# Small-head attention: which engine copies which turned head, and when the output product is issued

**Trace summary.** How to read it: one execution, slowest core, us unless ns; L and a number is a source line. 1 busy time by engine, 2 the same in 40 slices (tenths; PEclk the granted TensorE clock), 3 DMA queues, 4 the chain that set the end, 5 groups by cost and what they waited for, 6 DMA issues and landing times. The chain is left out here.

```text
span 2217.9 us, 34815 instructions
## 1 busy us (share of the span) xinstructions
PE 1811.9 (82%) x12218; PEld 1317.7 (59%) x12218; DVE 1254.3 (57%) x2525; ACT 796.2 (36%) x1875; POOL 266.8 (12%) x299
## 2 busy tenths in 40 slices
PE   0499999996688592999599999997996697399977
PEld 0255655554565461666488888886664475266654
DVE  3356666666465425667576666666785222456562
ACT  1154444442243130555233343332563121144430
POOL 0000000000000102100032232221210101142210
PEclk9999999998698595999799999998798699599995
DMA  4200000000500112000111111111442310100000
GB/s 147 83 8 8 8 7 7 7 0 5 176 1 0 43 46 58 22 15 9 40 39 55 39 38 52 43 38 26 120 119 81 119 31 30 60 15 15 16 10 17
DMA packets 71456, 91.58 MB, mean 41 GB/s; under 512 B 9579, under 2 KB 61931, under 8 KB 71279
## 3 DMA queue, kind: packets, MB, share of 16 engines
q1 hardware_dynamic: 69710, 82.73, 12.1%
q0 software_dynamic: 1536, 3.67, 0.6%
q10 hardware_dynamic: 96, 3.67, 0.4%
HBM read 83.63 MB, written 10.09 MB: 42 GB/s over the span
## 5 line engine op out<-in xcount | busy, mean ns | idle before, releaser
L1337 DVE TENSOR_REDUCE a_nmax<-ps 112x2 f32<-112x750 f32 x192 | 171.4, 934 | 109.3 <-PE ps L1168 68.4
L1188 PEld LDWEIGHTS ps<-ident,a_probs 112*125 112x125 f32 x1152 | 157.3, 193 | 86.8 <-DVE a_probsT L1329 43.6
L1188 PE MATMUL ps<-ident,a_probs 112*125 112x112 f32 x1152 | 195.1, 292 | 12.7 <-DVE a_probsT L1329 12.7
L1259 ACT ACTIVATE a_probs<-ps,a_nmax 112x375 f32<-112x375 f32 x384 | 188.4, 574 | 10.1 <-DVE a_nmax L1337 9.4
L1676 PE MATMUL ps<-e_x_high,e_w_high 128*114 128x448 f32 (+1 forms) x432 | 160.7, 372 | 24.0 <-DVE e_down_low L1801 14.5
L1677 PE MATMUL ps<-e_x_low,e_w_high 128*114 128x448 f32 (+1 forms) x432 | 159.1, 368 | 0.0
L1678 PE MATMUL ps<-e_x_high,e_w_low 128*114 128x448 f32 (+1 forms) x432 | 159.0, 368 | 0.0
L1329 DVE COPY a_probsT<-ps 125x336 f32<-125x336 f32 x288 | 136.5, 501 | 30.4 <-PE ps L1188 28.1
L222 PE MATMUL ps<-ident,xn 112*128 112x112 f32 x144 | 29.2, 398 | 148.8 <-DVE xn L182 136.8
L1735 ACT ACTIVATE e_sig<-ps 114x448 f32<-114x448 f32 (+1 forms) x108 | 58.6, 542 | 216.2 <-PE ps L1678 216.2
L1775 DVE TENSOR_TENSOR e_gated<-ps,e_sig 114x448 f32<-114x448 f32 (+1 forms) x108 | 67.0, 621 | 106.4 <-ACT e_sig L1735 106.4
(11 more groups left out here) (356 smaller groups left out, 3866.8 us busy)
## 6 DMA issues: line engine op xcount, KB each, us to landing
e_w<-in_L_ffn_W SPq DMA_DIRECT2D x16, 1024.0 KB, 9.8
e_w_loaded<-in_L_ffn_W SPq DMA_DIRECT2D x36, 341.0 KB
e_w<-in_L_ffn_w SPq DMA_DIRECT2D x16, 512.0 KB, 8.4
a_cT<-in_ctxT SPq DMA_DIRECT2D x16, 375.0 KB, 3.0
e_down_loaded<-in_L_ffn_W SPq DMA_DIRECT2D x18, 228.0 KB
sorted_x<-in_zeros ACTq DMA_DIRECT2D x2, 1792.0 KB, 12.1
e_x_tile<-sorted_x SPq DMA_DIRECT2D x14, 256.0 KB, 2.8
sorted_y<-e_o_tile SPq DMA_DIRECT2D x28, 128.0 KB, 1.7
```

Source lines behind the costliest of these rows:

```text
L1188: last = nc.tensor.transpose(ps[0:KT, TURN[at % 2], t * TQ:(t + 1) * TQ], probs[:, at % 8, t * KT:(t + 1) * KT], ident[0:TQ, 0:TQ])
L1259: nc.scalar.activation(probs[:, (4 * i + j) % 8, :], ps[0:TQ, j, 0:CK], ACT.Exp, bias=nmax[:, i % 8, j:j + 1]).then_inc(exped, 1)
L1337: nc.vector.tensor_reduce(nmax[:, i % 8, 2 * pair:2 * pair + 2], ps[0:TQ, 2 * pair:2 * pair + 2, 0:CK], AX.X, ALU.max, negate=True).then_i ...
```

**Old kernel.**

- median of 3 runs: 2216.23 us (2215.17 to 2222.22)
- profiled execution: time, span: 2219.74 us, 2217.9 us
- whole span, busy: PE 1811.9 (82%), DVE 1254.3 (57%), ACT 796.2 (36%), POOL 266.8 (12%)
- linear, 890 to 1068 us: PE 161.73 of 178 us, DVE 121.45, ACT 94.50; granted clock 1.00
- raw, 1549 to 1690 us: PE 125.32 of 141 us, DVE 106.49, ACT 79.28; granted clock 0.91
- rope, 1942 to 2146 us: PE 191.31 of 204 us, DVE 125.06, ACT 95.88; granted clock 1.00

**Task.**

```python
q, k, v = x_norm @ Wq + bq, ctx @ Wk + bk, ctx @ Wv + bv    # layer 2 ("raw") has no projections
# layer 3 ("rope") turns q and k by position and applies the context mask
scores = einsum('bhqd,bhkd->bhqk', q, k) / sqrt(16)         # its own scale in each layer
out = einsum('bhqk,bhkd->bhqd', softmax(scores), v)         # heads side by side
x = x + gate * (out @ Wo + bo)
```

**Change tried.** Heads 0 and 1 of a group are turned one after the other directly behind the scores, and ScalarE copies both; heads 2 and 3 are turned at the end of the step as before, and VectorE copies both. Before, ScalarE copied head 0 alone and VectorE the other three. O moves from the fourth group of the next batch entry to the first group of the one after it (behind the values' product), the projections q, k0, k1 move one group, s1 loses O ahead of it, B comes last of the opening pieces, and the loop has one step more. In the rope call GpSimd takes the key's first half ahead of the query from the second batch entry on.

```diff
--- before.py
+++ after.py
@@ -968,21 +968,21 @@
     linear, rope, raw = [kind == k for k in ("linear", "rope", "raw")]
     HD, G, GROUPS_ALL = 16, 4, 4 * B
     TURN, OUT, PIECE = (4, 5), 6, 7
-    first = {"linear": ["B", "q", "k0", "k1"], "rope": ["B", "q", "k0", "s0", "k1", "s1"], "raw": []}[kind]
-    places = {"linear": {0: (["v01"], [], ["q"]), 1: (["v2"], [], ["k0"]), 2: (["R"], [], ["k1"]), 3: (["H"], ["O"], [])},
-              "rope": {0: (["v01"], [], ["q"]), 1: (["v2"], [], ["k0"]), 2: (["R"], ["s0"], ["k1"]), 3: (["H"], ["O", "s1"], [])},
-              "raw": {0: ([], [], []), 1: ([], [], []), 2: (["R"], [], []), 3: (["H"], ["O"], [])}}[kind]
+    first = {"linear": ["q", "k0", "k1", "B"], "rope": ["q", "k0", "s0", "k1", "s1", "B"], "raw": []}[kind]
+    places = {"linear": {0: (["v01"], ["O"], []), 1: (["v2"], [], ["k0"]), 2: (["R"], [], ["q"]), 3: (["H"], [], ["k1"])},
+              "rope": {0: (["v01"], ["O"], []), 1: (["v2"], [], ["k0"]), 2: (["R"], ["s0"], ["q"]), 3: (["H"], ["s1"], ["k1"])},
+              "raw": {0: ([], ["O"], []), 1: ([], [], []), 2: (["R"], [], []), 3: (["H"], [], [])}}[kind]
 
     def pieces(i, at):
 
         n, out = i // G, []
         for name in places[i % G][at]:
-            m = n - 1 if name in "RHO" else n if name[0] == "v" else n + 1
+            m = n - 2 if name == "O" else n - 1 if name in "RH" else n if name[0] == "v" else n + 1
             if 0 <= m < B:
                 out.append((name, m))
         return out
 
-    STEPS = GROUPS_ALL + G
+    STEPS = GROUPS_ALL + G + 1
     order = [(name, 0) for name in first] + [p for i in range(STEPS) for at in range(3) for p in pieces(i, at)]
     number = {p: k + 1 for k, p in enumerate(order)}
 
@@ -1086,13 +1086,15 @@
                         last = g_.tensor_scalar(qm[p][:, odd, :, :], q_sb[:, 0, :, :], mask[:, odd:odd + 1], None, ALU.mult)
                     last.then_inc(qm_ready, 1)
                 else:
-                    pool.wait_ge(piece_read, number["q", n])
-                    for odd in range(2):
-                        g_.tensor_tensor(q_cos[:, odd, :, :], q_sb[:, 0, :, :], bcast(cosq[:, odd, :], 1, KD), ALU.mult).then_inc(q_turned, 1)
-                        g_.tensor_tensor(q_sin[:, odd, :, :], q_sb[:, 1, :, :], bcast(sinq[:, odd, :], 1, KD), ALU.mult).then_inc(q_turned, 1)
-                    pool.wait_ge(q_turned, 4 * n + 4)
-                    g_.tensor_tensor(qm[p][:], q_cos[:], q_sin[:], ALU.add).then_inc(qm_ready, 1)
-                    for k in range(KD):
+                    for k in ((None, 0, 1) if n == 0 else (0, None, 1)):
+                        if k is None:
+                            pool.wait_ge(piece_read, number["q", n])
+                            for odd in range(2):
+                                g_.tensor_tensor(q_cos[:, odd, :, :], q_sb[:, 0, :, :], bcast(cosq[:, odd, :], 1, KD), ALU.mult).then_inc(q_turned, 1)
+                                g_.tensor_tensor(q_sin[:, odd, :, :], q_sb[:, 1, :, :], bcast(sinq[:, odd, :], 1, KD), ALU.mult).then_inc(q_turned, 1)
+                            pool.wait_ge(q_turned, 4 * n + 4)
+                            g_.tensor_tensor(qm[p][:], q_cos[:], q_sin[:], ALU.add).then_inc(qm_ready, 1)
+                            continue
                         pool.wait_ge(piece_read, number[f"k{k}", n])
                         g_.tensor_tensor(kT[p][:, k, :], k_raw[:, k, :], cosk[:], ALU.mult).then_inc(k_cos_ready, 1)
                         pool.wait_ge(k_sin_ready, 2 * n + k + 1)
@@ -1180,10 +1182,7 @@
                 if i == GROUPS_ALL - 1:
                     pe.wait_ge(exped, at + 1)
                 if at >= 2:
-                    if j == 2:
-                        pe.wait_ge(copied_act, i + 1)
-                    else:
-                        pe.wait_ge(copied_dve, 3 * i + (1 if j == 3 else j - 1))
+                    pe.wait_ge(copied_act if j >= 2 else copied_dve, 2 * i + j - 1)
                 for t in range(3):
                     last = nc.tensor.transpose(ps[0:KT, TURN[at % 2], t * TQ:(t + 1) * TQ], probs[:, at % 8, t * KT:(t + 1) * KT],
                                                ident[0:TQ, 0:TQ])
@@ -1192,8 +1191,8 @@
             def values(i):
                 n, g = divmod(i, G)
                 p = n % 2
-                pe.wait_ge(copied_act, i + 1)
-                pe.wait_ge(copied_dve, 3 * i + 3)
+                pe.wait_ge(copied_act, 2 * i + 2)
+                pe.wait_ge(copied_dve, 2 * i + 2)
                 if g == 0:
                     pe.wait_ge(ones_ready, 2)
                     if raw:
@@ -1216,10 +1215,9 @@
                     scores(i)
                 if before_:
                     turn(i - 1, 0)
+                    turn(i - 1, 1)
                 for name, n in pieces(i, 0):
                     piece(name, n)
-                if before_:
-                    turn(i - 1, 1)
                 if 2 <= i <= GROUPS_ALL + 1:
                     values(i - 2)
                 for name, n in pieces(i, 1):
@@ -1259,10 +1257,11 @@
                 nc.scalar.activation(probs[:, (4 * i + j) % 8, :], ps[0:TQ, j, 0:CK], ACT.Exp, bias=nmax[:, i % 8, j:j + 1]).then_inc(exped, 1)
 
             def copy_turned(i):
-                act.wait_ge(turned, 4 * i + 1)
                 if i >= 2:
                     act.wait_ge(heads_ready, i - 1)
-                nc.scalar.activation(probsT[:, 4 * i % 8, :], ps[0:KT, TURN[0], 0:3 * TQ], ACT.Copy).then_inc(copied_act, 1)
+                for j in range(2):
+                    act.wait_ge(turned, 4 * i + j + 1)
+                    nc.scalar.activation(probsT[:, (4 * i + j) % 8, :], ps[0:KT, TURN[j], 0:3 * TQ], ACT.Copy).then_inc(copied_act, 1)
 
             def copy_heads(n):
                 act.wait_ge(heads_ready, 4 * n + 4)
@@ -1324,7 +1323,7 @@
             def copy_turned(i, j):
                 at = 4 * i + j
                 dve.wait_ge(turned, at + 1)
-                if j == 1 and i >= 2:
+                if j == 2 and i >= 2:
                     dve.wait_ge(heads_ready, i - 1)
                 nc.vector.tensor_copy(probsT[:, at % 8, :], ps[0:KT, TURN[at % 2], 0:3 * TQ]).then_inc(copied_dve, 1)
 
@@ -1338,8 +1337,6 @@
                                                 negate=True).then_inc(max_ready, 1)
                 for name, n in pieces(i, 0):
                     piece(name, n)
-                if 1 <= i <= GROUPS_ALL:
-                    copy_turned(i - 1, 1)
                 for name, n in pieces(i, 1):
                     piece(name, n)
                 if 1 <= i <= GROUPS_ALL:
```

**Predicted.** TensorE's stream was taken to bound the linear stage and ScalarE's chain the raw one. Terms −6.5 − 4 − 2 + 4 = −8.5 us gave 2207.7 us; predicted 2208 us, 8 in 10 between 2200 and 2217.

**After the run.** The kernel now needs 0.59% less time.

| | before | after |
|---|---|---|
| median of 8 runs each | 2219.10 us | 2207.18 us (2199.91 to 2209.52) |
| ratio after to before, 95% interval | | 0.9941 (0.9925 to 0.9957) |
| profiled execution, span | 2217.9 us | 2207.6 us |

The change makes the kernel 0.6% faster, about 12 us by the medians. The three calls of the function did not share the gain. The next table gives, from the starts of the score products and of the layer norms in each trace, what one call takes and what one batch entry (four groups) takes once the loop repeats itself. A call is counted from the last copy of its normalised input to the next layer norm's first instruction; the rope call is counted from its first scores, and what lies before them is told apart as its opening.

A forecast was written before the change was run, and what follows sets the result against it.

The forecast's parts named there:

- Linear: Linear stage, TensorE: most of the fourth turn's 4.6 us and the output product's 3.6 us of waiting goes; net −6.5 us.
- Raw: Raw stage: ScalarE's second copy lengthens two groups of four from 3.92 to 4.37 us; +4 us over 8 batch entries.
- Rope: Rope stage: turned keys' 3.5 us wait goes, about half returns for the heads' copy; with other waits, −4 us.
- The openings: Linear and rope stages: starting with the query projection, not the bias product, saves perhaps 1 us each; −2 us.
- The way to the other side: ScalarE's 4.37 us chain also limits linear and rope groups, the product's new wait eats the rest: 2220 us.

**Why the prediction was right, and which term was off.**

The change was forecast 8.5 us faster (2208 us, 2200 to 2217); it measured 2207.18 us, 11.9 us below the 2219.10 of the kernel before. That the times agree within 1 us is partly luck: the forecast started from the median of three runs, 2216.23 us, which lies 2.9 us below the median of eight. What makes the kernel faster is the linear call, 8.41 us, and it needs both halves of the change; the rope call adds 3.6 us with its opening, and the raw call adds nothing, since what the moved pieces save there the second copy on ScalarE takes back.

**Linear: forecast −6.5 us, measured −7.5 us without the opening; the mechanism was right.** Two waits of TensorE were to go: the fourth turn's for VectorE's copy of head 1 (4.6 us) and the output product's for the heads' copy (3.6 us). They fell to 0.4 and 1.0 us. What the forecast did not say is that they hide each other. With the copies alone changed, the output product still waits 3.6 us, and a batch entry goes from 21.53 to 20.88 us. With the pieces alone moved, the turns' wait grows from 4.6 to 6.8 us, and the entry takes 21.62 us, no gain. With both it takes 20.52 us: −1.01 us, where the two halves by themselves add up to −0.56 us. And the order alone is no cure: with head 1 turned early but still copied by VectorE, behind 1.78 us of maxima, the turns wait 6.7 us and the entry takes 21.80 us.

**Raw: forecast +4 us, measured +0.3 us. This term was mis-sized, because the step before it was misread.** The forecast let ScalarE's second copy (0.45 us) lengthen the loop of scores, copies, exponentials and scores from 3.92 to 4.37 us. The loop did lengthen, and it does set the pace: the scores wait for the exponentials, and putting that one copy back on VectorE takes a batch entry from 16.92 to 16.32 us. But the loop came to 4.20 us. Before the change the copy was not what the exponentials waited for last. They also need VectorE's first maximum:

```profile
1594.27 0.94 DVE L1337 TENSOR_REDUCE a_nmax<-ps 112x2 f32<-112x750 f32 x1 [0.54 <-PE ps L1168]
```

It ends at 1595.21 us, and the exponentials start at 1595.24. In each of the three kernels with one copy on ScalarE they start 0.03 us after that end, in every one of 20 groups of raw's steady loop. With two copies they start 0.31 us after it, and 0.33 us after the second copy's start. So the loop ran through the maxima, and the single copy had about 0.13 us to spare (0.46 us from its start to the exponentials, where 0.33 is enough). The second copy adds 0.34 us from start to start, less the 0.13 us to spare, and the copies start 0.05 us later after the scores. So the exponentials move from 1.91 to 2.18 us after the scores' start, and the loop grows by 0.28 us.

The group with the heads' turn R, which was to stay at 4.33 us, fell to 4.21. Its fourth turn had waited 0.44 us for VectorE's copy of head 1; that wait is gone, and ScalarE's loop sets its pace too. Per batch entry the two plain groups lost 0.29 and 0.28 us, the group with R gained 0.11 and the one that had O gained 0.47 (4.77 to 4.30): nothing in sum, where 0.5 us of loss was forecast.

On such a chain the Trainium skill's page "ScalarE: Activation LUTs" (section "What ACT_TABLE_LOAD costs") says that activations in succession overlap by about 93 ns. The traces agree: 0.11 us here, from 2 × 0.45 − 0.79. By that page's figure the second copy would have been put down at about 0.36 us (an estimate, 0.45 less 0.093), still above the measured 0.28. The time that the single copy had to spare makes most of the difference.

**Rope: forecast −4 us, measured −3.0 us.** The turned keys' wait for the output's update (3.5 us) went as forecast. The wait for the heads' copy that came in its place was to be about half of it and is 2.6 us, three quarters. The wait for the heads (3.1 us) stayed, as it had to, since that piece did not move. This gain belongs to the pieces: with the copies alone a rope batch entry takes 26.72 us, as before (26.70), and with the pieces alone 26.22. With both it takes 26.40, since the early turn of head 1 delays the output product by the 0.15 us told below. Which of the moved pieces carries the gain, no run separates.

**The openings: forecast −2 us, measured −1.5 us** (0.94 in linear, 0.57 in rope), with the query projection first and the bias product last. No run put this order back by itself, but the traces sort by it: linear's opening took 14.00 us in both kernels with the old order (before, and with the copies alone) and 13.06 to 13.60 us in the three with the new one.

**The way to the other side did not open.** ScalarE's longer loop was feared as a new limit for linear groups with little projection work. It needs 4.20 us, and the two shortest such groups take 4.53 and 4.68 us. The output product's wait for VectorE to empty the shared bank behind the value projection did come, as forecast, and it is small: the product starts 0.85 us after the value products begin, against 0.70 us with the pieces moved alone, where head 1's late turn leaves VectorE more time. The group that took it in goes to 5.95 us, against 5.82 before and 5.78 with the pieces alone. Over eight batch entries that is about 1.2 us in the linear call and as much in the rope call, far from enough to eat the gain.

The sum comes to −11.7 us against the forecast −8.5: the difference is raw's term (3.7 us), with linear 1 us better and rope and the openings 1.5 us worse.

**What to carry to other kernels.**

Two waits in neighbouring groups of one in-order loop can cover each other: with one cured, the time goes to the other, so price them together and try them together. When a copy moves to another engine, follow the new engine's loop in every stage that shares the code: the copy that freed TensorE in the linear call lengthened ScalarE's loop in the raw call, where VectorE's copy would have cost 0.6 us less per batch entry. Before pricing one more instruction in a chain, look up what released the next one: an idle gap too short to be listed hid that the exponentials hung on VectorE's maxima and not on the copy (0.03 us behind the one's end in every group). Then price the instruction by the distance from start to start of its like (0.34 us here), not by its duration in the profile (0.45 us), and take off what the engine had to spare.

**What the hardware showed beside that.**

ScalarE overlaps successive instructions visibly: copies of 0.45 us follow each other after 0.34 us (0.79 for two), and four exponentials of 0.59 us (mean) take 1.97 us. The profile's mean duration overstates the step of such a chain by 0.11 to 0.13 us.

In the rope call's opening the same products ran at two clocks. TensorE had been idle for about 20 us ahead of them in both kernels. With the whole change the granted clock was 0.50, that is 1.2 GHz, and four key products took 2.87 us each time; in the profile of the pieces alone the mean was 0.87, the first query products ran as slowly (434 ns each in both), and the key products took 1.53 us. The other three profiles show 2.87 us for them as well. In the one that differs the opening took 34.80 us instead of 41.30, 6.5 us less; this execution, 2201.93 us, lies 8.4 us below the median of its kernel (2210.32). The stretches by clock (columns: stretch and length, busy time of PE, PEld, DVE, ACT and POOL, granted clock, share and GB/s of DMA), first of the whole change, then of the pieces alone:

```profile
1914.00:1936.00 22.00, 17.37 (x40) 9.45 (x44) 1.35 (x4) 3.52 (x7) 7.88 (x12) 0.50 0.12 36
```

```profile
1914.00:1929.00 15.00, 10.98 (x40) 6.89 (x40) 1.22 (x2) 3.52 (x7) 7.90 (x12) 0.87 0.17 52
```

Nothing in the two programs differs there, and no run was made to find what decides it.
